# Sorting 32 sequences by expert in seven uneven groups instead of eight even ones

**Trace summary.** One profiled execution on the slowest core, in us unless ns is written; L12 is line 12 of the kernel. 1 busy time (PEld: TensorE's weight loads), 2 busy tenths in 40 slices (PEclk: granted clock), 3 DMA queues, 4 the chain that ended last, 5 costly groups with the idle time before them and its releaser, 6 DMA issues. The chain is left out here.

```text
span 3411.4 us, 63128 instructions
## 1 busy us (share of the span) xinstructions
PE 2949.0 (86%) x21952; PEld 1433.0 (42%) x21952; DVE 2553.0 (75%) x5316; ACT 2333.5 (68%) x3058; POOL 1979.1 (58%) x2097
## 2 busy tenths in 40 slices
PE   3788889999999999999999999999999999984630
PEld 1223334444444444444444444444444444443420
DVE  6789988888788887888788888888788877631111
ACT  0455557877788877887788877887788778862430
POOL 4144434545466666766666656666676666664455
PEclk7889999999999999999999999999999999996865
DMA  3123224443455555555654445554655454455863
GB/s 104 38 76 106 69 69 142 123 124 101 132 139 139 151 146 153 157 154 146 173 153 139 136 144 142 153 162 131 175 160 156 128 153 140 136 152 163 237 160 88
DMA packets 232155, 464.78 MB, mean 136 GB/s; under 512 B 35488, under 2 KB 120352, under 8 KB 230816
## 3 DMA queue, kind: packets, MB, share of 16 engines
q1 hardware_dynamic: 182256, 390.85, 37.9%
q0 software_dynamic: 49152, 67.27, 9.7%
q10 hardware_dynamic: 432, 2.63, 0.2%
HBM read 270.42 MB, written 155.66 MB: 125 GB/s over the span
## 5 line engine op out<-in xcount | busy, mean ns | idle before, releaser
L1538 DVE TENSOR_REDUCE negm<-psum 128x2 f32<-128x1024 f32 x1024 | 1235.0, 1221 | 256.8 <-PE psum L774 242.1
L1040 ACT ACTIVATE probs<-psum 128x1024 f32<-128x1024 f32 x1024 | 1034.6, 1025 | 526.8 <-PE psum L788 518.3
L801 PE MATMUL psum<-probs,vaug 128*32 128x512 f32 x4096 | 559.4, 617 | 1.0 <-ACT probs L1040 0.9
L1192 POOL DMA_INDIRECT shd<-ys,places x256 | 400.0, 1562 | 193.8 <-DMA shd<-shs 78.0
L774 PE MATMUL psum<-kS,qS 48*128 48x512 f16 x2048 | 394.9, 395 | 98.2 <-DVE negm L1538 87.7
L788 PE MATMUL psum<-qS,kS 50*128 50x512 f16 x2048 | 388.7, 387 | 33.4 <-DVE negm L1538 18.0
L1178 POOL DMA_INDIRECT xs<-xr,slots x256 | 256.3, 1001 | 179.0 <-DVE xr L1501 110.4
L1144 POOL CAST eh_h<-gel 128x512 f16<-128x512 f32 x161 | 102.3, 636 | 323.3 <-ACT gel L1019 322.7
L774 PEld LDWEIGHTS psum<-kS,qS 48*128 48x128 f16 x2048 | 96.5, 93 | 456.4 <-DVE negm L1538 210.0
L1106 POOL TENSOR_TENSOR rstd<-veps,minus_half 128x4 f32<-128x4 f32 x128 | 135.6, 1059 | 248.1 <-DVE veps L1220 248.0
L717 PE MATMUL psum<-xT,wbuf 128*128 128x256 f16 x1932 | 242.2, 276 | 17.2 <-DMA wbuf<-wexp 17.0
(11 more groups left out here) (186 smaller groups left out, 6167.8 us busy)
## 6 DMA issues: line engine op xcount, KB each, us to landing
wbuf<-wexp SPq DMA_DIRECT2D x161, 512.0 KB, 4.7
ys<-yt SPq DMA_DIRECT2D x184, 256.0 KB, 3.1
xt<-xs SPq DMA_DIRECT2D x161, 257.0 KB, 4.1
xs<-xs SPq DMA_DIRECT2D x64, 257.0 KB, 3.4
xin<-x_dram SPq DMA_DIRECT2D x32, 512.0 KB
qS<-rot_h SPq DMA_DIRECT2D x256, 64.0 KB
kS<-rot_h SPq DMA_DIRECT2D x256, 64.0 KB
x<-x_dram SPq DMA_DIRECT2D x32, 512.0 KB, 6.7
```

Of the source, the lines that this page charges most:

```text
L801: last = mm(pv[32 * j:32 * j + 32, :], vaug[:, s.n % 2, kt, 4 * g + j, :], probs[:, n % 2, j, :], start=(kt == 0), stop=(kt == 3))
L1040: A(flat(probs[:, n % 2, 2 * p:2 * p + 2, :]), pair(("C", s.n, m)), ACT.Exp, scale=SM).then_inc(exp_done, 1)
L1192: nc.gpsimd.indirect_dma_start(out=shd[:, n % 2, t, :], out_offset=None, in_=ys[g], in_offset=bass.IndirectOffsetOnAxis(ap=places[:, n, k ...
L1538: V.tensor_reduce(negm[:, qt, :, j], pair(("A", seq, n)).rearrange("p (a b) -> p a b", b=L), axis=AX.X, op=ALU.max, negate=True).then_inc( ...
```

**Starting point.**

| what | before |
|---|---|
| time, median of three (lowest to highest) | 3405.32 us (3399.08 to 3405.84) |
| the profiled execution, its time and its span | 3413.2 us, 3411.4 us |
| mean granted TensorE clock | 0.943 |
| busy over the span: TensorE, VectorE, ScalarE, GpSimd | 86%, 75%, 68%, 58% |
| busy from 400 to 500 us (before the tiles): TensorE, VectorE, ScalarE, GpSimd | 85.09, 89.97, 53.34, 42.72 us of 100 |
| busy from 700 to 800 us (tiles run): the same four | 98.28, 84.07, 78.95, 50.83 us of 100 |
| busy from 1500 to 1900 us: the same four | 385.36, 336.10, 313.54, 265.95 us of 400 |
| busy from 3200 to 3300 us (tail): the same four | 48.01, 16.27, 43.77, 43.32 us of 100 |

**Reference program.**

```python
x = x + _layernorm(_L0_attn_ref(_layernorm(x), Wq, bq, Wk, bk, Wv, bv, Wo, bo))
x = x + _layernorm(_L0_ffn_ref(_layernorm(x), router_w, router_bias, sw1, sw3, sw2, ew1, ew2))

def _L0_ffn_ref(x, ...):
    xf = x.reshape(-1, C)
    shared_out = silu(xf @ sw1) * (xf @ sw3) @ sw2
    s = sigmoid(xf @ router_w.T)
    _, topk_idx = top_k(s + router_bias, 2)
    gates = s_sel / s_sel.sum(...)            # of the two experts taken
    comb = ...                                # gates by expert, 0 elsewhere
    h = gelu(einsum('nd,edh->neh', xf, ew1))
    y = einsum('neh,ehd->ned', h, ew2)
    return shared_out + einsum('ned,ne->nd', y, comb)
```

**Change tried.** One line is changed; every other size follows from it.

```diff
-GROUPS = (4,) * 8
+GROUPS = (5, 5, 5, 5, 4, 4, 4)
 TS = 256
 LO = [sum(GROUPS[:g]) for g in range(len(GROUPS))]
 HI = [lo + n - 1 for lo, n in zip(LO, GROUPS)]
 NTL = [(2 * L * n) // TS + NE - 1 for n in GROUPS]
 NTILES = sum(NTL)
```

**Forecast.** TensorE was taken to bound the full frames, with VectorE busiest in frame 5, at 90%. About -8 us in full frames, +2 in frame 5 and +15 in the tail made some 9 us slower: 3414 us, range 3394 to 3436.

**Effect.** Run time went down by 0.9%.

The change made the kernel faster: 3371.66 us (median of seven, 3364.89 to 3389.24) against 3405.32 us (3399.08 to 3411.24), a ratio of 0.991 with a 95% interval of 0.9887 to 0.9934. The profiled execution took 3366.96 us. It lies 5 us under its median and that of before 8 us over its own, so the two traces are 46 us apart and the medians 34.

A forecast was written before the change was run, and what follows sets the result against it.

The forecast's parts named there:

- Frames 10, 15 and 20 with three tiles: no gain to some 5 us each.: Full frames that get three tiles while the rest get six: each predicted between no gain and some 5 us.
- Frame 5 without tiles: 0 to 5 us longer.: Frame 5, losing six tiles: 0 to 5 us longer, from 86 us a frame without tiles against 80; +2 summed.
- The full frames lose two tiles, at most 8 us.: Frames 6 to 32, full of TensorE work, have 153 tiles instead of 155: at most 8 us gained, -8 summed.
- the 4.0 us for which a tile keeps TensorE busy: TensorE busy time per expert tile, 4.0 us; seven tiles would give 28 us if TensorE set the pace everywhere.
- Tail: 10 to 25 us longer.: After frame 32, ten sums left instead of nine: 10 to 25 us longer, extra tile included; +15 summed.

**Why the prediction was wrong.**

The prediction was 3414 us, slower; the kernel became 34 us faster (3371.66 against 3405.32 us, ratio 0.991). The main cause of the gain is that three groups now end with three empty tile places (frames 10, 15 and 20 begin three tiles instead of six). At such an end TensorE no longer waits for the weights of the next group, and less for VectorE. Frames are measured from one start of the router's exponential to the next, once in each frame: the usual one takes 91.05 us, and the six frames at these three ends took 2.7 us more than usual in all. With the same 177 tiles in the same groups, but spread so that no place is empty there, the same six frames took 36.3 us more than usual, and frames 6 to 32 were only 8 us shorter than before the change instead of 45. That kernel took 3438.46 us, 67 more than the changed one, but some 34 of these are a further sum that its spread leaves for the tail.

- **"Frames 10, 15 and 20 with three tiles: no gain to some 5 us each."** This step failed. I priced the tiles that go and not the place where they go. These are the frames in which VectorE makes the tile table. Before, such a frame took up to 99.6 us and the next up to 95.1, where others take 91; after, 92.5 and 90.5. Four such ends up to frame 20 cost 34.5 us above the usual before, and three cost 2.7 after. Both waits stood in the profile: 17.0 us of idle time for expert weights in the row of the first product, and 87.7 us for VectorE's maxima in the row of the scores, 21.6 of them in five frames with the table. I read the busy time in those rows and not the idle time beside it, and did not ask in which frames it lay.
- **The wait for weights** was 2.7 to 3.65 us, once per group. The loads for a new group were issued three in a row in the new group's first frame, 6.1 us before the first product that needed one. With three empty places the old group's last tiles are done in time for the loads to go out in the frame before: the first load now leaves at 1069.01 us for a product at 1085.16. The two later ends, in frames 24 and 28, lost this wait with no place empty: there the groups change inside a frame, and the loads leave one by one. These two cost 20.5 us above the usual before and 8.2 after, which I had not priced either. With these loads asked for earlier in the kernel before, with its 184 tiles, it took 3380.06 us, 26.5 less than without (3406.58 us, timed together). By the two traces, which are 29.2 us apart, 19.7 of the gain lie in the frames and 11.7 in the tail, and 2.2 go the other way before the tiles begin; that the loads shortened the tail is not shown.
- **The wait for VectorE** was 3.8 to 4.5 us in the frames with the table, and is 1.4 to 1.8 in the frames with three tiles. There the table, VectorE's nineteen small steps that assign rows to tiles, took 5.6 us instead of 9.4. The trace shows which steps were longer: 0.17 us became 1.01 where GpSimd worked on 128x512 tiles, and both ended within 0.04 us of each other. The Trainium skill says in "GPSIMD Engine Reference", section "Key points", that GpSimd shares its SBUF interfaces with VectorE and contends with instructions that have two SBUF inputs or use a two-port mode. The trace agrees for its steps beside GpSimd's elementwise work: one-input reductions kept their time there (0.22 us at L1343, 0.42 us at L1365, as in frame 4), while the step with two inputs at L1344 took 0.95 us instead of 0.22 and the cast at L1369 1.04 instead of 0.18. Beside GpSimd's gathers (L1192) alone, two-input steps were not longer (0.35 us at L1347 and L1352), and in frames 15 and 20 of the changed kernel, where GpSimd gathered all along, the table took 5.7 us as well. That fewer tiles on GpSimd is what shortened the table is read from these traces; no run changed GpSimd's work alone. In the changed kernel's frame 24, with six tiles, the table took 6.8 us and TensorE hardly waited; in its frame 28, also with six, the table took 9.4 us, TensorE waited 3.36 us and the frame took 98 us. So the number of tiles in the frame is not all of it; that it is how GpSimd's work lies beside the table is a reading and not tested.
- **The table can't be hidden by cutting it up.** In three pieces between the maxima it made the kernel before 3414.31 us, 8 us slower, with two waits of 2.74 and 1.50 us in place of one of 4.41.
- **The clock** made most of these waits dearer than their length. The granted clock of TensorE was 0.68 in the 10 us around the wait of 4.41 us and 0.83 around that of 3.65, with matmuls of 0.61 us where 0.39 is usual (the levels of 1.2 and 2.4 GHz). It fell behind all five long waits for VectorE and four of the five for weights; behind the one of 2.70 us it was 1.00, and that frame, 92.6 us, was the shortest of the five. In the changed kernel it was 1.00 in the 10 us of the table and of the next group's first product in frames 10 and 11, and 0.76 in the 10 us around the wait of 3.36 us in frame 28. The Trainium skill, "TensorE: Matmul & The Clock Gate", section "Part 1", says that idling throttles this clock and activity releases it, which agrees.
- **"Frame 5 without tiles: 0 to 5 us longer."** Wrong, and by a misreading. I took the count on the line of the softmax's exponentials for exponentials: 39 per 100 us with tiles against 38 without, so that frames with tiles seemed shorter (80 us against 86). Six of the 39 were loads of ScalarE's function table, 1.28 us each; without tiles, from 400 to 500 us, there was none. By the starts of an instruction that runs once in a frame, the step from frame 4 to 5 is 90.6 us with tiles and 81.9 without. Frames 4 to 6 became 8.2 us shorter in all, which the change gains once for six tiles. Line sums would have shown it: the line had 1206.55 us over the stretches, its exponentials 1034.6 in the page.
- **"The full frames lose two tiles, at most 8 us."** Not shown either way. With the empty places gone, frames 6 to 32 were 8.4 us shorter than before the change, but in that kernel the ends of the groups cost 44.6 us above the usual where they cost 55.0 before, and this difference is already more than the 8.4. Its frames that begin five tiles took 90.7 to 94.4 us; the same frames of the changed kernel, with six, took 90.7 to 91.8. So no run shows that one tile fewer shortens a full frame; the 4.0 us for which a tile keeps TensorE busy was not its price there.
- **"Tail: 10 to 25 us longer."** Right: 373.0 us after the last frame's mark against 361.2, 11.8 longer, for one more sum and one more tile. That is no fixed price: one sum more still, in the kernel without empty places, made it 34 us longer again.

The sum in the prediction's own terms: +2 for frame 5 was -8.2, -8 for the full frames together with the frames of three tiles was -45.3, +15 for the tail was +11.8, and 4.5 us of the traces' difference lie in work that did not change.

**What to carry to other kernels.**

In a pipeline with periodic work (a table, a first load of a group), look at the length of each period's frames one by one before the price of a piece of work: 91 us in most and 99 in every fourth said where the time was. A place left empty next to the periodic work can be worth more than the work left out. When a count of instructions on a line serves as a clock, split it by instruction first, and see that it adds up to the known total.

**What the runs showed of the hardware.**

- A VectorE instruction on 8 elements a partition with two inputs took 1.01 us instead of 0.17 beside a GpSimd instruction of 1.17 us, and ended with it (1206.86 and 1206.84 us). A table of nineteen small steps took 9.4 to 10.6 us where it met much of GpSimd's work, and 5.6 to 5.7 us where GpSimd stood still or only gathered.
- The five frames of the kernel before in which TensorE waited 3.8 to 4.5 us for VectorE took 97.6 to 99.6 us, 6 to 9 more than usual, with a granted clock of 0.66 to 0.83 over 10 us there.
- A shorter wait did not always leave the clock alone. Waits of 1.42 to 1.80 us in the changed kernel left it at 1.00; one of 1.80 us in the kernel with the early weights came with 0.84 and a frame of 96.1 us.
- The line of ScalarE's exponentials had 134 table loads of 1283 ns, 171.9 us in all, beside 1034.6 us of exponentials.
